# Scores one step further ahead in a decoder's self-attention, and two fp16 parts instead of three bf16 parts in its expert stage

## The chip, the cores and the metric

The kernel runs on the 8 cores of one Trainium2 chip. Each core takes 512 of the 4 x 1024 query rows (half of one batch entry) and works alone. The metric is the device time of the slowest core, in microseconds, as the median of several runs. Engines are named as in the profile: PE is TensorE (PEld its weight loads), DVE is VectorE, ACT is ScalarE, POOL is GpSimd, SP the engine that issues the transfers.

## The reference, cut to what matters

One decoder layer is computed: `x = x + self_attention(layernorm(x))`, then `x = x + cross_attention(layernorm(x), ctx)` with 77 context rows, then `x = x + experts(layernorm(x))`. The change touches the first and the last.

```python
# self-attention, 16 heads of 16 channels, 1024 keys
score = (einsum('bthd,bshd->bhts', q + u_bias, k) + rel_shift(einsum('bthd,phd->bhtp', q + v_bias, p))) / 4
ctx = einsum('bhts,bshd->bthd', softmax(score), v)
# experts: 8 heads, the 16 best of 64 + 64 keys, pairs of keys name one of 4096 experts
final_scores, pk = top_k(all_scores, 16)
hidden = gelu(einsum('btd,bthkd->bthk', x_norm, expert_down[final_idx]))
out = einsum('bthk,bthkd->btd', hidden * relu(final_scores), expert_up[final_idx])
```

## The kernel before

**Self-attention.** A core has `STEPS` = 64 steps: 16 heads times 4 tiles of 128 queries (`QTILES`). One step `s` passes over all engines. PE computes the scores of 128 queries against 1024 keys in two banks, odd and even (`scores`, L302 and L303, 8 matmuls of 512 columns, most operands split in a high and a low part). ACT copies the odd bank to SBUF (`copy_odd`, L413). DVE joins both banks and takes the row maximum (`pair_scores`, two custom instructions at L504 and the small L508 that makes `nmax`). ACT takes the exponential (`exp`, L417). PE transposes the probabilities (`transposes`, L313, two groups), ACT writes their high part in fp16 (`high`, L424) and DVE the low part (`low`, L535). PE multiplies them by the values (`context`, L330), and once in a head DVE sums the value parts (`sums`, L528 and L530), which POOL scales (`normalise`, L662 and L665).

The positional part of the scores needs for each head a rotated query: `CHUNKS` = 2 chunks of 256 queries in a head. For a chunk `g` PE makes `ps_a` (`sc_chunk`, L285), DVE multiplies it twice by the trigonometric table (`products`, L518 into r1 and L519 into r2), POOL combines them (`combine`, L640 and L642), ACT makes the high part (`uv_highs`, L430) and POOL the low part (`uv_lows`, L648). These are used one head later.

Each engine has its own written list, so the order in the loop over `s` is the order on the engine. In step `s` it is: PE `scores(s)`, `context(s-2)`, `transposes(s-1)`, and the chunk in the first two steps of a head. ACT: `copy_odd(s)`, `high(s-1)`, `exp(s)`, `uv_highs` of the chunk of the step before. DVE: `pair_scores(s)`, `sums`, `low(s-1)`, `products` of the chunk. POOL: `combine` and `uv_lows` of the chunk, `normalise`. All buffers between them (`ps_s`, `odd`, `sx`, `probs`, `ps_t`) have two places; `scores(s)` waits for `nmax` of step s-2, and the transposes of a step for the low parts of the one before. In the first three steps the projections of the values (`values`, `value_high`, `value_over`, `value_parts`) run between them, and in step 62 (`KEYS_AT`) PE projects the cross-attention's keys. SP loads each head's operands some steps ahead.

**Experts.** Four tiles `t` of 128 tokens. DVE finds the best keys and pairs (`positions`, `pair_sums`, `ranks_of_pairs`), makes one-hot tables of the picks (`look_up`, L1750 and L1752), PE transposes them and the scores (`pick_transposes`), ACT copies (`copy_picks`), DVE makes row and column numbers (`numbers`) and one-hots over the experts (`one_hots`: L1779 `colhot`, L1783 `colw` = column one-hot times each score part, L1787 `rowhot`). A quarter of the rows is made by ACT (`rows`, L1679 to L1688). PE multiplies them to a 128 x 32 weight table for each token (`weights`, L1615: one matmul for each token and score part, 8 groups of 16 tokens), ACT copies each group (L1703), POOL multiplies it by the gelu of `hidden` (`product`, L1858; the last four groups of the last tile on DVE, L1798), and PE forms the result (`result`, L1630). `gelu` of the next tile overwrites what POOL's `product` reads, so it waits for all eight of them (`gw_ready`), and it follows `copy_topf` (L1673) in ACT's list, which waits for DVE's positions of the next keys (L837). The score is split in three bf16 parts by POOL (`score_parts`, L1847 to L1851).

## Time and profile before

| | us |
|---|---|
| median of 3 runs | 578.83 (578.58 to 579.55) |
| the profiled execution's own time | 580.07 |
| its span, slowest core (core 2) | 578.3 |
| spans of the eight cores | 570.1 to 578.3 |
| self-attention loop, first to last exponential | 40.4 to 283.8 |
| cross-attention | about 290 to 378 |
| expert stage | 378 to 578.3 |

Busy times of the page: PE 493.9 us, DVE 479.3, ACT 352.7, POOL 172.7. Times in rows are microseconds from the span's start; a row of the timeline is start, duration, engine, line, operation, and in brackets the idle time before it with what ended it. Instructions overlap slightly on an engine, so the time that one costs its engine is best read as the distance between two starts. The rows are those of core 2.

### The profile page before, as it was taken

Reading aid. Unit: us, or ns where it says so; the run is one execution under the profiler, and the core shown is the slowest. Engines: PE = TensorE matmul, PEld = TensorE weight load, DVE = VectorE, ACT = ScalarE, POOL = GpSimd, SP = SyncE. Lnnn points to the kernel's source line nnn. Section 1 sums busy time; section 2 is a strip of 40 time slices with the busy share of each in tenths; the row PEclk is TensorE's granted clock in tenths of the full one; section 3 lists DMA queues with packets and bytes.
Section 4 is the critical chain, followed back from the end, with each engine's and each line's share of the span. In section 5 each row is a group of like instructions: output and inputs, shape, how many; then the busy total and the mean of one; then the engine's idle time right before and its main releaser. Section 6 shows DMA issues by size and latency. Waiting matters only on the chain. (4 is left out here: it accounts for less than half of the span.)

```text
span 578.3 us, 13392 instructions; the slowest of 8 cores (570.1 to 578.3 us)
## 1 busy us (share of the span) xinstructions
PE 493.9 (85%) x5070; PEld 414.7 (72%) x5070; DVE 479.3 (83%) x1611; ACT 352.7 (61%) x609; POOL 172.7 (30%) x216
## 2 busy tenths in 40 slices
PE   1989988988899888988788989489399999789978
PEld 1367877777777777777567968268398889679966
DVE  4668988988998888888778566689999999999860
ACT  2347778777777777777635552135963962872840
POOL 3056444433344333443262000010260161071040
PEclk9999999999999999999989796579699999979989
DMA  6433222211122222227379000000000000000000
GB/s 149 129 81 64 44 39 39 40 36 37 36 42 40 40 40 41 38 47 238 106 245 350 31 1 1 1 0 2 3 3 2 1 13 1 1 12 2 1 12 9
DMA packets 19772, 29.15 MB, mean 50 GB/s; under 512 B 6396, under 2 KB 14332, under 8 KB 19324
## 3 DMA queue, kind: packets, MB, share of 16 engines
q1 hardware_dynamic: 19708, 28.30, 19.0%
q8 instruction: 40, 0.66, 0.5%
q14 instruction: 24, 0.20, 0.1%
HBM read 18.72 MB, written 1.05 MB: 34 GB/s over the span
## 5 line engine op out<-in xcount | busy, mean ns | idle before, releaser
L302 PE MATMUL b_ps_s<-g_trig_r,b_uv 128*128 128x512 f32 x384 | 112.4, 401 | 0.6 <-DVE g_room L571 0.6
L504 DVE CUSTOM_DVE_ANT_0 b_sx<-b_ps_s,b_odd 128x512 f32<-128x512 f32 x128 | 83.0, 685 | 26.2 <-ACT b_odd L413 24.7
L424 ACT CAST b_pT<-b_ps_t 128x512 f16<-128x512 f32 x128 | 68.8, 589 | 35.2 <-PE b_ps_t L313 35.2
L417 ACT ACTIVATE b_probs<-b_sx,b_nmax 128x1024 f32<-128x1024 f32 x64 | 73.9, 1154 | 20.4 <-DVE b_nmax L508 20.4
L535 DVE TENSOR_TENSOR b_pT<-b_ps_t,b_pT 128x512 f16<-128x512 f32 x128 | 81.5, 678 | 0.1
L302 PEld LDWEIGHTS b_ps_s<-g_trig_r,b_uv 128*128 128x128 f32 x384 | 67.6, 188 | 12.1 <-DVE g_room L571 1.0
L1858 POOL TENSOR_TENSOR g_bench<-g_room,g_bench 128x512 f32<-128x512 f32 x28 | 39.5, 1443 | 105.9 <-ACT g_bench L1703 105.6
L313 PE MATMUL b_ps_t<-g_ident,b_probs 128*128 128x128 f32 x512 | 68.7, 277 | 1.4 <-DVE b_pT L535 1.3
L330 PEld LDWEIGHTS b_ps_o<-g_vr,b_pT 128*128 128x128 f16 x1024 | 29.8, 96 | 48.9 <-DVE b_pT L535 47.6
L1583 PE MATMUL f_ps_h<-g_xrT,g_dn 128*128 128x128 f32 x512 | 58.9, 276 | 2.3 <-ACT g_room L1695 2.3
L1583 PEld LDWEIGHTS f_ps_h<-g_xrT,g_dn 128*128 128x128 f32 x512 | 57.8, 192 | 3.1 <-ACT g_room L1695 2.7
L648 POOL TENSOR_TENSOR b_uv<-g_uvf,b_uv 128x512 fp32r<-128x512 f32 x32 | 41.1, 1284 | 61.4 <-ACT b_uv L430 61.4
L330 PE MATMUL b_ps_o<-g_vr,b_pT 128*128 128x49 bf16 x1024 | 36.2, 185 | 26.4 <-DVE b_pT L535 26.4
L1630 PE MATMUL f_ps_y<-g_up,g_bench 128*128 128x256 f32 x256 | 56.6, 380 | 1.2 <-issue 1.2
L1615 PE MATMUL f_ps_w<-f_colw,f_rowhot 128*128 128x32 bf16 x1536 | 41.7, 180 | 18.0 <-ACT g_bench L1703 16.6
L313 PEld LDWEIGHTS b_ps_t<-g_ident,b_probs 128*128 128x128 f32 x512 | 54.9, 140 | 2.9 <-ACT b_probs L417 2.6
L1615 PEld LDWEIGHTS f_ps_w<-f_colw,f_rowhot 128*128 128x128 bf16 x1536 | 40.7, 99 | 20.4 <-issue 19.5
L1630 PEld LDWEIGHTS f_ps_y<-g_up,g_bench 128*128 128x128 f32 x256 | 48.2, 190 | 8.0 <-issue 1.7
L303 PE MATMUL b_ps_s<-g_ks,g_qu 128*128 128x512 f32 x128 | 50.0, 391 | 0.0
L640 POOL TENSOR_TENSOR g_uvf<-g_r 128x256 f32<-128x256 f32 x32 | 23.6, 738 | 83.4 <-DVE g_r L518 83.4
L1695 ACT ACTIVATE g_room<-f_ps_h 128x512 f32<-128x512 f32 x32 | 19.7, 618 | 35.9 <-PE f_ps_h L1583 35.3
L1683 ACT ACTIVATE f_rowhot<-g_iota,f_minus_row 128x128 bf16<-128x128 bf16 x128 | 38.5, 424 | 0.1
(234 smaller groups left out, 884.9 us busy)
## 6 DMA issues: line engine op xcount, KB each, us to landing
g_ks<-g_room SPq DMA_DIRECT2D x64, 64.0 KB, 2.4
g_dn<-in_f_dnT_dram SPq DMA_DIRECT2D x1, 4096.0 KB, 18.1
g_up<-in_f_up_dram SPq DMA_DIRECT2D x1, 4096.0 KB, 29.2
g_qv<-g_km SPq DMA_DIRECT2D x64, 32.0 KB
g_bench<-in_f_wqT_dram SPq DMA_DIRECT2D x1, 2048.0 KB, 10.7
a_x<-in_x_dram SPq DMA_DIRECT2D x4, 256.0 KB, 5.1
g_qu<-g_xrT SPq DMA_DIRECT2D x32, 32.0 KB, 2.0
g_qu<-g_x SPq DMA_DIRECT2D x32, 32.0 KB, 2.0
```

Of the source, the lines that this page charges most:

```text
L302: nc.tensor.matmul(ps_s[:, s % 2, w, :], uv[:, u, pu, w, q], trig_r[:, pt, w, :], start=(n == 0), stop=False)
L303: nc.tensor.matmul(ps_s[:, s % 2, w, :], qu[:, u, q], ks[:, u, w * PAIRS:(w + 1) * PAIRS], start=False, stop=True).then_inc(ready, 1)
L313: mm = nc.tensor.transpose(ps_t[:, g, j * P:(j + 1) * P], probs[:, s % 2, (4 * g + j) * P:(4 * g + j + 1) * P], ident[:, :])
L330: mm = nc.tensor.matmul(ps_o[:, at:at + VW], pT[:, s % RING, part, j, :], vr[:, j, h, 0:VW], start=(j == 0 and part == 0), stop=(j == NT - ...
L417: nc.scalar.activation(probs[:, s % 2, :], sx[:, s % 2, :], ACT.Exp, bias=nmax[:, s % 2:s % 2 + 1]).then_inc(exp_done, 1)
L424: nc.scalar.copy(pT[:, s % RING, 0, 4 * g:4 * g + 4, :], ps_t[:, g, :].rearrange("p (j n) -> p j n", j=4)).then_inc(hi_done, 1)
L504: nc.vector.tensor_tensor_reduce(out=sx[:, s % 2, n * PAIRS:(n + 1) * PAIRS], in0=ps_s[:, s % 2, 0, :], in1=odd[:, s % 2, :], scale=SCALE, ...
L535: nc.vector.tensor_tensor(pT[:, s % RING, 1, keys_of, :], ps_t[:, g, :].rearrange("p (j n) -> p j n", j=4), pT[:, s % RING, 0, keys_of, :] ...
L648: nc.gpsimd.tensor_tensor(uv[:, h % 2, 1, :, cols], uvf[:, n, :, :], uv[:, h % 2, 0, :, cols].bitcast(F32), ALU.subtract).then_inc(uv_low, 1)
L1583: mm = nc.tensor.matmul(ps_h[:, g % 2, j * P:(j + 1) * P], dn[:, k, (4 * g + j) * P:(4 * g + j + 1) * P], xrT[:, k, t * P:(t + 1) * P], st ...
L1615: mm = nc.tensor.matmul(ps_w[:, g % 2, j * NC:(j + 1) * NC], rowhot[:, tok // PAIR, :, tok % PAIR], colw[:, n, tok // PAIR, :, tok % PAIR] ...
L1630: mm = nc.tensor.matmul(ps_y[:, 0:D], wd[:, c, :], up[:, c, :], start=(c == 0), stop=(c == NC - 1))
```

## The change

In self-attention `AV_LAG` goes from 2 to 3, and all but `scores` and `copy_odd` moves one step later against them. Step `s` is now: PE `scores(s)`, `transposes(s-2)`, `context(s-3)`, chunk. ACT `copy_odd(s)`, `high(s-2)`, `exp(s-1)`, `uv_highs`. DVE `pair_scores(s-1)`, `sums`, `low(s-2)`, one product. The two products of a chunk stand in two steps instead of one: `rotation_at` puts the first product of chunk n of head k in step 4(k-1) + 2n - 1 and the second in the step behind it, so that from step 1 on each step has one. The loop has one iteration more.

In the expert stage all 16-bit tables change from bf16 to fp16, and the score is divided by a unit (the row's largest score times 2^-14) and split in two parts instead of three (`WPARTS` 3 to 2). That adds three small DVE instructions to `ranks_of_pairs`; POOL's `score_parts` has three instructions instead of five; `total` multiplies by the unit again.

```diff
-        AV_LAG = 2
+        AV_LAG = 3
...
-            if s < AV_FIRST + QTILES:
+            if s < AV_FIRST + AV_LAG:
...
-        def chunk_due(s):
-
-            h, n = divmod(s, QTILES)
-            return (h + 1) * CHUNKS + n if n < CHUNKS and h + 1 < H else None
+        def rotation_at(g, second):
+
+            k, n = divmod(g, CHUNKS)
+            return max(0, (k - 1) * QTILES + 2 * n + second - 1)
+
+        def chunks_in(s):
+
+            return tuple(g for g in range(CHUNKS, H * CHUNKS) if rotation_at(g, 0) == s)
+
+        def products_in(s):
+
+            return tuple((g, second) for g in range(CHUNKS, H * CHUNKS) for second in range(2) if rotation_at(g, second) == s)
+
+        def rounded_in(s):
+
+            return tuple(g for g in range(CHUNKS, H * CHUNKS) if rotation_at(g, 1) + 1 == s)
...
+                if 2 <= s < STEPS + 2:
+                    transposes(s - 2, 0)
+                    transposes(s - 2, 1)
                 for n in contexts_in(s):
                     context(n)
-                if 1 <= s <= STEPS:
-                    transposes(s - 1, 0)
-                    transposes(s - 1, 1)
-                if chunk_due(s) is not None:
-                    sc_chunk(chunk_due(s))
+                for g in chunks_in(s):
+                    sc_chunk(g)
...
+                if 2 <= s < STEPS + 2:
+                    high(s - 2, 0)
+                    high(s - 2, 1)
                 if 1 <= s <= STEPS:
-                    high(s - 1, 0)
-                    high(s - 1, 1)
-                if s < STEPS:
-                    exp(s)
-                if s >= 1 and chunk_due(s - 1) is not None:
-                    uv_highs(chunk_due(s - 1))
+                    exp(s - 1)
+                for g in rounded_in(s):
+                    uv_highs(g)
...
-                if s < STEPS:
-                    pair_scores(s)
+                if 1 <= s <= STEPS:
+                    pair_scores(s - 1)
...
-                if 1 <= s <= STEPS:
-                    low(s - 1, 0)
-                    low(s - 1, 1)
-                if chunk_due(s) is not None:
-                    products(chunk_due(s))
+                if 2 <= s < STEPS + 2:
+                    low(s - 2, 0)
+                    low(s - 2, 1)
+                for g, second in products_in(s):
+                    product(g, second)
...
-                if chunk_due(s) is not None:
-                    combine(chunk_due(s))
-                    uv_lows(chunk_due(s))
+                for g in rounded_in(s):
+                    uv_lows(g)
+                for g, second in products_in(s):
+                    (combine_first, combine_second)[second](g)
...
+    nc.vector.max(most, val[:, :, 0])
...
+    TS(unit, most[:, 0:1], SCORE_UNIT, SCORE_LEAST, ALU.mult, ALU.max)
...
+    nc.vector.reciprocal(per_unit, unit)
...
-        WPARTS = 3
+        WPARTS = 2
...
-                after(nc.gpsimd.tensor_scalar(score[:, :].rearrange("p (k h) -> p h k", h=FH), val[:, :, :], 0.0, None, ALU.max))
+                after(nc.gpsimd.tensor_scalar(score[:, :].rearrange("p (k h) -> p h k", h=FH), val[:, :, :], 0.0,
+                                              per_unit[:, t:t + 1], ALU.max, ALU.mult))
                 after(copy(spart[:, 0, :], score[:, :]))
-                after(TT(score[:, :], score[:, :], spart[:, 0, :], ALU.subtract))
-                after(copy(spart[:, 1, :], score[:, :]))
-                TT(spart[:, 2, :], score[:, :], spart[:, 1, :], ALU.subtract).then_inc(spart_ready, 1)
+                TT(spart[:, 1, :], score[:, :], spart[:, 0, :], ALU.subtract).then_inc(spart_ready, 1)
```

## Rows read from the trace of the kernel before

**Rows 1.** Windows by stage: engines' busy time, instructions, granted clock, transfers.

```profile
466.00:513.00 47.00, 40.63 (x610) 38.23 (x606) 46.26 (x227) 29.38 (x57) 13.35 (x13) 0.93 0.02 5
513.00:578.30 65.30, 57.57 (x778) 53.18 (x774) 43.19 (x154) 27.64 (x55) 14.48 (x15) 0.97 0.02 6
```

**Rows 2.** Timeline of DVE in a head: start, duration, idle before.

```profile
156.85 0.48 DVE L508 SCALAR_TENSOR_TENSOR b_nmax<-b_mx,b_shift 128x1 f32<-128x1 f32 x1
...
159.54 0.69 DVE L504 CUSTOM_DVE_ANT_0 b_sx<-b_ps_s,b_odd 128x512 f32<-128x512 f32 x1 [1.01 <-ACT b_odd L413]
...
162.79 0.69 DVE L504 CUSTOM_DVE_ANT_0 b_sx<-b_ps_s,b_odd 128x512 f32<-128x512 f32 x1 [0.49 <-ACT b_odd L413]
...
164.14 0.22 DVE L508 SCALAR_TENSOR_TENSOR b_nmax<-b_mx,b_shift 128x1 f32<-128x1 f32 x1
...
165.47 0.68 DVE L518 TENSOR_TENSOR g_r<-b_ps_a,g_trig_q 128x512 f32<-128x512 f32 x1
...
166.67 0.68 DVE L504 CUSTOM_DVE_ANT_0 b_sx<-b_ps_s,b_odd 128x512 f32<-128x512 f32 x1
...
168.01 0.22 DVE L508 SCALAR_TENSOR_TENSOR b_nmax<-b_mx,b_shift 128x1 f32<-128x1 f32 x1
...
168.14 0.35 DVE L528 TENSOR_REDUCE b_ctx_sum<-b_ps_o 128x64 f32<-128x192 f32 x1
...
168.50 1.26 DVE L535 TENSOR_TENSOR b_pT<-b_ps_t,b_pT 128x512 f16<-128x512 f32 x2
```

**Rows 3.** Timeline of SP, POOL and ACT in the same head.

```profile
152.18 2.40 SPq L1968 DMA_DIRECT2D g_qv<-g_km  x4
...
154.64 1.28 POOL L648 TENSOR_TENSOR b_uv<-g_uvf,b_uv 128x512 fp32r<-128x512 f32 x1 [2.26 <-ACT b_uv L430]
...
156.58 0.74 POOL L642 TENSOR_TENSOR g_uvf<-g_r 128x256 f32<-128x256 f32 x1
...
161.14 1.15 ACT L417 ACTIVATE b_probs<-b_sx,b_nmax 128x1024 f32<-128x1024 f32 x1 [0.34 <-DVE b_nmax L508]
```

**Rows 4.** Timeline of one whole step on PE, with ACT's high parts.

```profile
163.92 0.86 PE L302 MATMUL b_ps_s<-g_trig_r,b_uv 128*128 128x512 f32 x3
...
165.76 0.57 PE L330 MATMUL b_ps_o<-g_vr,b_pT 128*128 128x49 bf16 x16
...
166.18 1.07 PE L313 MATMUL b_ps_t<-g_ident,b_probs 128*128 128x128 f32 x8
...
166.91 1.07 ACT L424 CAST b_pT<-b_ps_t 128x512 f16<-128x512 f32 x2 [0.80 <-PE b_ps_t L313]
...
167.00 0.48 PE L285 MATMUL b_ps_a<-g_qv,g_wp 128*128 128x256 f32 x2
...
167.32 0.85 PE L302 MATMUL b_ps_s<-g_trig_r,b_uv 128*128 128x512 f32 x3
```

**Rows 5.** Timeline of DVE: the second step's first join.

```profile
42.38 0.68 DVE L504 CUSTOM_DVE_ANT_0 b_sx<-b_ps_s,b_odd 128x512 f32<-128x512 f32 x1
```

**Rows 6.** Line L508 alone: min/median/max ns, first and last start.

```profile
L508 DVE SCALAR_TENSOR_TENSOR b_nmax<-b_mx,b_shift x64: 218/220/500, 39.7 to 283.4; 128x1 f32<-128x1 f32 x64
```

**Rows 7.** Timeline between the third and the fourth expert tile.

```profile
493.02 0.23 ACT L1679 ACTIVATE f_minus_row<-f_row 128x32 f32<-128x32 bf16 x1 [3.05 <-DVE f_row L1761]
...
503.74 3.50 DVE L1783 TENSOR_TENSOR f_colw<-f_colhot,f_wpart 128x2048 bf16<-128x2048 bf16 x3
...
507.77 11.44 POOL L1858 TENSOR_TENSOR g_bench<-g_room,g_bench 128x512 f32<-128x512 f32 x8 [26.03 <-ACT g_bench L1703]
...
518.71 1.33 ACT L1673 CAST f_topf<-g_topi 128x256 bf16<-128x256 uint32 x1 [1.81 <-DVE g_topi L837]
```

**Rows 8.** Timeline of the last tile's end.

```profile
552.42 8.00 PE L1615 MATMUL f_ps_w<-f_colw,f_rowhot 128*128 128x32 bf16 x288 [2.71 <-ACT g_bench L1703]
...
555.11 1.08 ACT L1703 COPY g_bench<-f_ps_w 128x512 f32<-128x512 f32 x1 [0.19 <-PE f_ps_w L1615]
...
561.58 14.05 PE L1630 MATMUL f_ps_y<-g_up,g_bench 128*128 128x256 f32 x64 [1.15 <-issue]
```

More of the change, by code:

```diff
@@ L46 @@
 PAIR = 2
+SCORE_UNIT, SCORE_LEAST = 2.0 ** -14, 1e-30
 PARTS_Q = (0, 0, 1, 1)
@@ L509, in pair_scores, with product @@
                                                in1=shift[:, :], op0=ALU.max, op1=ALU.subtract, reverse1=True).then_inc(nmax_ready, 1)
-            def products(g):
-                n = g % CHUNKS
-                cols = slice(n * QT, (n + 1) * QT)
+            def product(g, second):
+                cols = slice(g % CHUNKS * QT, (g % CHUNKS + 1) * QT)
                 dve.wait_ge(a_ready, g + 1)
                 if g >= 1:
-                    dve.wait_ge(uv_ready, 2 * g)
-                nc.vector.tensor_tensor(r1[:, :, :], ps_a[:, :, :], trig_q[:, 0:2, cols], ALU.mult).then_inc(rot_done, 1)
-                nc.vector.tensor_tensor(r2[:, :, :], ps_a[:, :, :], trig_q[:, 1:3, cols], ALU.mult).then_inc(rot_done, 1)
+                    dve.wait_ge(uv_ready, 2 * g + second - 1)
+                nc.vector.tensor_tensor((r1, r2)[second][:, :, :], ps_a[:, :, :], trig_q[:, second:second + 2, cols],
+                                        ALU.mult).then_inc(rot_done, 1)
             def sums(h):
@@ L606, in _ @@
             dve.wait_ge(tq_in, 16)
-            products(0)
+            product(0, 0)
+            product(0, 1)
             unit_low(5)
-            products(1)
+            product(1, 0)
+            product(1, 1)
             unit_low(6)
@@ L633, in _, with combine_first @@
         def _(pool):
-            def combine(g):
+            def combine_first(g):
                 n = g % CHUNKS
@@ L680, in _ @@
             for g in range(CHUNKS):
-                combine(g)
+                combine_first(g)
+                combine_second(g)
                 uv_lows(g)
@@ L859, in best_sums, with ranks_of_pairs @@
     return last
-def ranks_of_pairs(nc, then, cand, val, cf, ab, val_ready):
+def ranks_of_pairs(nc, then, cand, val, cf, ab, val_ready, most, unit, per_unit):
     TS, STT = nc.vector.tensor_scalar, nc.vector.scalar_tensor_tensor
@@ L1486, in experts @@
         y = sb("f_y", [P, D])
-        identb = sb("f_identb", [P, P], BF16)
-        topf = sb("f_topf", [P, 2, K, FH], BF16)
+        identb = sb("f_identb", [P, P], FP16)
+        topf = sb("f_topf", [P, 2, K, FH], FP16)
         cf = sb("f_cf", [P, 8, FH * K])
-        ab = sb("f_ab", [P, 2, FH * K], BF16)
+        ab = sb("f_ab", [P, 2, FH * K], FP16)
         score = sb("f_score", [P, FH * K])
-        spart = sb("f_spart", [P, 3, FH * K], BF16)
+        spart = sb("f_spart", [P, 2, FH * K], FP16)
+        most = sb("f_most", [P, 8])
+        unit = sb("f_unit", [P, QTILES])
+        per_unit = sb("f_per_unit", [P, QTILES])
         minus_row = sb("f_minus_row", [P, P // 4])
-        hi = sb("f_hi", [P, P], BF16)
-        col = sb("f_col", [P, P], BF16)
-        pickT = sb("f_pickT", [P, 2, P], BF16)
-        row = sb("f_row", [P, P], BF16)
-        wpart = sb("f_wpart", [P, 3, P], BF16)
-        rowhot = sb("f_rowhot", [P, P // PAIR, P, PAIR], BF16)
-        colhot = sb("f_colhot", [P, P // PAIR, NC, PAIR], BF16)
-        eq1 = bench[:, NC * P:].bitcast(BF16).rearrange("p (j n) -> p j n", j=K)
-        eq = (cf[:, :, :].rearrange("p a n -> p (a n)").bitcast(BF16).rearrange("p (j n) -> p j n", j=K), eq1)
-        colw = sb("f_colw", [P, 3, P // PAIR, NC, PAIR], BF16)
+        hi = sb("f_hi", [P, P], FP16)
+        col = sb("f_col", [P, P], FP16)
+        pickT = sb("f_pickT", [P, 2, P], FP16)
+        row = sb("f_row", [P, P], FP16)
+        wpart = sb("f_wpart", [P, 2, P], FP16)
+        rowhot = sb("f_rowhot", [P, P // PAIR, P, PAIR], FP16)
+        colhot = sb("f_colhot", [P, P // PAIR, NC, PAIR], FP16)
+        eq1 = bench[:, NC * P:].bitcast(FP16).rearrange("p (j n) -> p j n", j=K)
+        eq = (cf[:, :, :].rearrange("p a n -> p (a n)").bitcast(FP16).rearrange("p (j n) -> p j n", j=K), eq1)
+        colw = sb("f_colw", [P, 2, P // PAIR, NC, PAIR], FP16)
         gel = room.rearrange("p (c n) -> p c n", n=P)
@@ L1512, in experts @@
         ps_y = pb("f_ps_y", [P, HALF])
[L1513 removed]
+        ps_p = ps_w[:, 0, P:3 * P].bitcast(FP16)
         ps_k = (ps_x[:, 0:P], ps_w[:, 0, 0:P])
@@ L1805, in total @@
                 dve.wait_ge(y_ready, t + 1)
-                TT(y[:, :], ps_y[:, 0:D], x2[:, t, :], ALU.add).then_inc(y_done, 1)
+                STT(out=y[:, :], in0=ps_y[:, 0:D], scalar=unit[:, t:t + 1], in1=x2[:, t, :], op0=ALU.mult, op1=ALU.add).then_inc(y_done, 1)
             dve.wait_ge(tables_in, TABLES * 16)
@@ L1817, in _ @@
                     then(best_sums(nc, cand, val), carry=True)
-                ranks_of_pairs(nc, then, cand, val, cf, ab, val_ready)
+                ranks_of_pairs(nc, then, cand, val, cf, ab, val_ready, most[:, :], unit[:, t:t + 1], per_unit[:, t:t + 1])
                 look_up(t)
```

15 lines of the change are left out of this document (8 added, 7 removed).

## The prediction

> **What bounds the kernel now.** I read the page first: PE and DVE are both busy for 83 to 85% of the span, so the share of busy time decides nothing, and each stage is read by its timeline. The table by stage shows the expert stage: in the third tile's 47.0 us DVE is busy for 46.26, in the last tile's 65.3 us PE is for 57.57 and DVE for 43.19 [rows 1]. So DVE sets the first three tiles, PE the last one.
>
> In the self-attention loop DVE's timeline is the one to read. From one `nmax` to the next, with no idle time between, it is 168.01 - 164.14 = 3.87 us, and two products of 0.60 each are in it ((166.67 - 165.47)/2) [rows 2]. A step without products is thus 2.67, and the head's `sums` put 0.36 between L528 and the low part that follows (168.50 - 168.14). The work of a head on DVE is 4 x 2.67 + 4 x 0.60 + 0.36 = 13.44 us. The loop's 64 `nmax` start from 39.7 to 283.4, 63 steps of 3.87, or 15.5 a head [rows 6]. The 2 us between are mostly these: DVE idle for 1.01 and 0.49, both times until ACT has copied the odd bank; and one `nmax` of 0.48 instead of 0.22 [rows 2].
>
> The idle time comes from a chain. In the two steps with products DVE sets the pace (3.87). In the others it is exp, copy of the odd bank, two joins, `nmax`, next exp: from exp at 161.14 [rows 3] to the end of `nmax` at 164.36 [rows 2] and some 0.1 more, 3.3 us, and longer by a `uv_highs` in one of them. A step costs the larger of the two, and since products come in pairs, DVE is overfull in two steps and starved in two.
>
> **The attention part.** It removes the link from `copy_odd(s)` to `pair_scores` of the same step: the joins of step s-1 find their odd bank copied an iteration ago. And it spreads the products, one to each step: DVE's work is then 2.67 + 0.60 = 3.27 in each, 3.63 with `sums`. Nothing is removed from any engine.
>
> What else could be late? I follow one iteration from the start of `nmax(s-1)` at 0. PE starts `scores(s+1)` at about 0.3. It needs 1.84 for them (163.92 to 165.76), 0.42 for a context, 0.82 for the transposes, 0.32 for a chunk, in every second step (differences of starts in [rows 4]): 3.24 on average, 12.96 a head, under DVE's 13.44. The first transposes start at 2.14, the first high part 0.73 later (166.18 to 166.91) and takes 0.58, so DVE can start `low0(s-1)` at 3.5. It wants it at 3.27 + 0.14 = 3.41. The 0.1 is not lost each time: this path spans two steps, 3.5 + 1.19 + 0.60 + 1.34 = 6.63, or 3.32 a step. In the step with `sums` it is longer, since PE's context now stands behind the transposes: 2.14 + 0.82 + 0.42 + 0.2 = 3.6, then sums 0.36 and 3.13 to the second next `nmax`, 7.07 for two steps. A head by this path is 6.63 + 7.07 = 13.7 instead of 13.44. ACT has four kinds of work in a step, about 1.1 + 0.5 + 1.0 + 0.3 = 2.9, and covers itself.
>
> POOL is the third. The 0.48 us `nmax` starts 0.27 after L642 and ends at 157.33, where L642 ends (157.32): it waited for POOL [rows 2, 3]. The Trainium skill (SBUF — State Buffer, "Who interferes with whom") says that VectorE's second port pair is shared with GpSimd and that the loser blocks for a whole instruction; the trace agrees here. In the new order `uv_highs` follows exp(s-1), and L648 (1.28 us) starts about 2.06 after `nmax(s-1)` and ends at 3.34, just where the next `nmax` stands (3.27), with the combine of 0.74 right behind it. If `nmax` slips in between, it costs 0.1; if it misses the gap, 0.7. This happens in two steps of a head. I take 0.1 each: 13.7 + 0.2 = 13.9 us a head. Bounds: 13.44 (DVE alone) and 13.7 + 1.4 = 15.1.
>
> The start costs. The first joins now stand behind a value step and two products, where the second joins stand before, at 42.38 [rows 5], so `nmax(0)` comes at 42.38 + 1.34 = 43.7 instead of 39.7 [rows 6]. Carried on by hand: value step (with a wait of 0.5), product and joins put `nmax(1)` at 46.9; the last value step waits for PE until about 49.1, then 0.6 + 1.3 + 0.6 + 1.3 puts `nmax(2)` at 52.9; low parts, product and joins give `nmax(3)` at 56.2. From there 15 heads of 13.9 are 208.5. In the last head PE projects the keys in iteration 62 as before, and no products are left, together +0.9. The last `nmax` then starts at 56.2 + 208.5 + 0.9 = 265.6 instead of 283.4: **17.8 us** (bounds: 15 x 13.44 gives 258.7, 24.7 less; 15 x 15.1 gives 283.6, nothing). The drain behind it keeps its order.
>
> SP's queue: four transfers take 2.40 us to issue [rows 3], a head's 13 about 8. A rotation's operands are needed one step earlier than before, six steps (20 us) behind their trigger; the cross-attention's 14 loads have seven steps (24 us) for a head's last eight and their own issue, 13 us, and the landing. I cost both at nothing; if a head's load came late PE would wait for it, by about the 2.4 us of one load.
>
> **The expert part.** DVE saves one of three L1783 in each half: 3.50/3 = 1.17, twice a tile, 2.34 [rows 7]. The three small instructions of `ranks_of_pairs` are not in the trace; between 0.14 (start to start of L508) and 0.22 each [rows 2], 0.4 to 0.7 a tile; I take 0.4, as they stand between others. The 16-bit work keeps its durations (fp16 is as wide as bf16). POOL's two removed instructions are off the path.
>
> Not all of this arrives. The last tile starts with gelu, which waits for two things that come nearly together: DVE's positions (ACT's copy at 518.71) and POOL's eight products, 507.77 + 11.44 = 519.21 [rows 7]. The first gains 3 x (2.34 - 0.4) = 5.8. The second hangs on the row numbers of tile 2: ACT's rows start at 493.02, POOL's first product 14.75 later, its eighth another 11.44 [rows 7], and none of this gets shorter. Those row numbers gain only two `colw` savings less three groups of small instructions: 4.7 - 1.2 = 3.5. So the last tile starts **3.5** earlier, and POOL takes over as what comes last. Inside the last tile PE sets the time (hidden, a quarter of a result, picks), with 0.1 less for the narrower copy of the parts. At its end six groups go from PE to ACT and back: 1.33 us each (8.00/6), 0.87 with two parts; then the copy of 1.08 sets the pace, and 561.58 - 552.42 = 9.2 becomes about 7.6, **1.6** less [rows 8]. Together 3.5 + 0.1 + 1.6 = 5.2.
>
> The granted clock falls to 1.2 GHz for some microseconds behind each stretch in which PE waits for one-hots (0.93 and 0.97 are means over such dips) [rows 1]. PE now waits slightly longer there, and a dip could reach into `hidden` or the last result. I take 0.2 off: **5.0 us** (bounds 2 and 7.5, the latter if all of 5.8 arrived).
>
> **Sum.** 17.8 + 5.0 = 22.8. Against the profiled execution: 580.1 - 22.8 = 557.3, of which 1.8 lie outside the span (580.07 - 578.3). The profiled run lay 1.2 above the median of 578.83, so the forecast for the median is **556.0 us**.
>
> **Rivals.** *The change lands, but something near DVE fills the gap* (PE at 13.0 a head with half a microsecond more a step in its waits, or `nmax` missing POOL's gap each time). For: both PE and POOL come within 0.2 us of DVE by the sums above. Against: PE waits of this kind are already in the trace's step of 3.87 and don't show. A head of 15.1 gives nothing, so 578.8 - 5.0 = 574. Chance 0.2.
>
> *Slower: the port.* If the order locks in so that each `nmax` starts just behind a POOL instruction, it waits 1.28 twice and 0.74 twice a head [rows 3], 4.0 us. Then a head is 13.7 + 4.0 = 17.7, the last `nmax` starts at 57.1 + 15 x 17.7 = 322.6, 39 later, and the time is 578.8 + 39 - 5 = 613. It decides from 1.7 us of wait a head on: (283.4 + 5.0 - 57.1)/15 = 15.4 a head breaks even. For: it is seen today, by 0.26 [rows 2]. Against: the gap above, and DVE's delay moves POOL's trigger with it. Chance 0.05.
>
> *Slower: fp16 rows at fp32 speed.* No DVE instruction with fp16 on all sides is in the trace. The products with fp32 take 0.60 us for 512 elements [rows 2], 2.4 for 2048, where bf16 needs 1.17: +1.2 on some 14 units a tile would be +17 us a tile, 60 in all: 634. The Trainium skill (VectorE: DVE Perf Modes, "What auto-detection actually checks") asks for tensors of 16 bits and step one, not for bf16; by that rule this case doesn't occur, and no row here shows it. Chance 0.02.
>
> *No effect*: a head of about 15.4, chance 0.02 within 0.2%.
>
> *Faster still*: DVE alone at 13.44 and the whole expert gain: 578.8 - 24.7 - 6 = 548. Chance 0.05 for below that.
>
> **How the numbers follow.** My forecast has 0.66, in 549 to 563. With 0.05 below 548 and the first rival's 0.2 spread from 563 to 574, I set the range to 548 to 569, which leaves out 0.05 below and about 0.15 above. 0.2% of the time, 1.2 us, is about what a measurement of this kernel tells from no change. Faster: 0.66 + 0.05 + 0.2 = 0.91; same 0.02; slower 0.07.
>
> **What the profile after would show.** DVE in the loop without the waits for `b_odd`, 13.7 to 14 us a head, first to last exponential about 222 us instead of 243. `nmax` means below 0.35 us. In the experts the ACT copy of `topf` no longer waiting just ahead of the fourth gelu, but gelu waiting for POOL's `g_bench`; L1783 x16. I would be wrong if DVE waits for `hi_done` (the high parts) or PE shows new idle time before L302, if L508 grows, or if L1750 to L1787 are longer than before.

## The result and the profile after

| | before | changed |
|---|---|---|
| median of 4 runs each, one chip | 578.71 us (578.13 to 579.55) | 563.05 us (561.19 to 563.25) |
| profiled execution, own time / span | 580.07 / 578.3 | 563.09 / 561.3 (core 3) |
| start of `nmax`, first and last | 39.7 and 283.4 | 44.6 and 271.9 |
| cross-attention behind it | 94.7 | 93.1 |
| expert stage (start of DVE's first to start of its last instruction) | 197.6 | 193.6 |

The ratio is 0.9721, with a 95% interval of 0.9697 to 0.9745. The forecast was 556.0 with a range of 548 to 569: the sign and the range held, and 7 of the 22.8 us of gain did not come. One thing is needed to read what follows: in some executions a die has a lower granted clock and takes longer; the medians here leave these out, and since the first eight experiments had few others (the kernel before, beside them, has medians of 593 and 596 us over all of its executions), these eight are compared by stages alone, and what was expected of their whole times stays untested.

In the loop there is one row to compare with [rows 6], the maximum that is now at L521, in the slowest core:

```profile
L521 DVE SCALAR_TENSOR_TENSOR b_nmax<-b_mx,b_shift x64: 219/222/718, 44.6 to 271.9; 128x1 f32<-128x1 f32 x64
```

The first comes 4.9 us later than before and the last 11.5 earlier, so the loop itself is 16.4 shorter. The longest single one has grown from 500 to 718 ns. The chain of waits of [rows 2] is gone: DVE waits for the odd bank nowhere. This is a whole head on DVE in the changed kernel (start, duration, idle time before; only L521, the two low parts L547 and the sums L540 are kept), 14.37 us from 149.96 to 164.33 where [rows 2] stand for 15.4:

```profile
149.96 0.26 DVE L521 SCALAR_TENSOR_TENSOR b_nmax<-b_mx,b_shift 128x1 f32<-128x1 f32 x1
...
153.89 0.22 DVE L521 SCALAR_TENSOR_TENSOR b_nmax<-b_mx,b_shift 128x1 f32<-128x1 f32 x1
154.03 1.28 DVE L547 TENSOR_TENSOR b_pT<-b_ps_t,b_pT 128x512 f16<-128x512 f32 x2
...
157.16 0.72 DVE L521 SCALAR_TENSOR_TENSOR b_nmax<-b_mx,b_shift 128x1 f32<-128x1 f32 x1
157.80 1.28 DVE L547 TENSOR_TENSOR b_pT<-b_ps_t,b_pT 128x512 f16<-128x512 f32 x2
...
160.93 0.22 DVE L521 SCALAR_TENSOR_TENSOR b_nmax<-b_mx,b_shift 128x1 f32<-128x1 f32 x1
161.19 1.29 DVE L547 TENSOR_TENSOR b_pT<-b_ps_t,b_pT 128x512 f16<-128x512 f32 x2
...
164.33 0.26 DVE L521 SCALAR_TENSOR_TENSOR b_nmax<-b_mx,b_shift 128x1 f32<-128x1 f32 x1
164.78 0.36 DVE L540 TENSOR_REDUCE b_ctx_sum<-b_ps_o 128x64 f32<-128x192 f32 x1 [0.20 <-PE b_ps_o L343]
```

The four steps take 3.93 (from 149.96 to 153.89, with the sums), 3.27, 3.77 and 3.40. DVE's own work is 3.27 in each and 0.36 more with the sums. So 0.50 is lost in the step at 157.16, 0.13 at 160.93 (the low part starts 0.26 behind the start of the maximum, not 0.14) and 0.30 in the step with the sums, 0.20 of it a marked wait for PE's context. Together 0.93 us a head. The late low part at 161.19 waits for ACT. This row holds the two high parts of that step, 0.59 each and slightly overlapping, so the first one ends at 161.16:

```profile
160.57 1.08 ACT L437 CAST b_pT<-b_ps_t 128x512 f16<-128x512 f32 x2 [0.82 <-PE b_ps_t L326]
```

POOL's timeline of the same stretch says what the 0.72 is:

```profile
155.89 1.28 POOL L665 TENSOR_TENSOR b_uv<-g_uvf,b_uv 128x512 fp32r<-128x512 f32 x1 [1.80 <-ACT b_uv L443]
157.14 0.72 POOL L654 TENSOR_TENSOR g_uvf<-g_r 128x256 f32<-128x256 f32 x1
...
163.28 1.28 POOL L665 TENSOR_TENSOR b_uv<-g_uvf,b_uv 128x512 fp32r<-128x512 f32 x1 [2.79 <-ACT b_uv L443]
164.53 0.72 POOL L654 TENSOR_TENSOR g_uvf<-g_r 128x256 f32<-128x256 f32 x1
```

The maximum at 157.16 is issued when L665 ends (157.17) and L654 has just started (157.14), and it ends with L654, 157.88 against 157.86. The one at 164.33 meets the end of the second L665 (164.56) and is done in 0.26, although L654 has begun by then, at 164.53. It is the same handover of POOL without a gap, met 0.2 us earlier.

In the experts these rows answer to [rows 7, 8]:

```profile
477.09 0.23 ACT L1704 ACTIVATE f_minus_row<-f_row 128x32 f32<-128x32 f16 x1 [3.85 <-DVE f_row L1786]
...
478.73 2.36 DVE L1808 TENSOR_TENSOR f_colw<-f_colhot,f_wpart 128x2048 f16<-128x2048 f16 x2
...
491.88 10.63 POOL L1882 TENSOR_TENSOR g_bench<-g_room,g_bench 128x512 f32<-128x512 f32 x8 [26.81 <-ACT g_bench L1728]
...
500.56 1.35 ACT L1698 CAST f_topf<-g_topi 128x256 f16<-128x256 uint32 x1 [1.22 <-DVE g_topi L856]
...
502.55 1.09 ACT L1720 ACTIVATE g_room<-f_ps_h 128x512 f32<-128x512 f32 x2 [0.64 <-POOL g_bench L1882]
...
535.06 1.85 PE L1640 MATMUL f_ps_w<-f_colw,f_rowhot 128*128 128x32 f16 x64 [3.52 <-ACT g_bench L1728]
...
542.75 15.77 PE L1655 MATMUL f_ps_y<-g_up,g_bench 128*128 128x256 f32 x64 [1.15 <-issue]
```

L1808 costs 1.18 for each 128x2048 of fp16, as bf16 did. The fourth gelu (L1720) now waits for POOL's products and not for the copy ahead of it: 491.88 + 10.63 = 502.51. The six groups at the end take 542.75 - 535.06 = 7.7 us, where [rows 8] show 9.2. But the last result takes 15.77 instead of 14.05. The windows show the granted clock there; the columns are as in [rows 1], and the second fence is core 1 of the same execution:

```profile
536.00:540.00 4.00, 3.18 (x112) 3.02 (x111) 1.61 (x2) 1.97 (x2) 4.00 (x4) 0.50 0.01 4
540.00:544.00 4.00, 2.85 (x59) 2.55 (x56) 2.44 (x3) 0.00 (x0) 0.02 (x1) 0.50 0.01 4
```

```profile
540.00:544.00 4.00, 4.00 (x21) 3.51 (x20) 0.00 (x0) 0.00 (x0) 0.00 (x0) 1.00 0.00 0
```

At 0.50 the granted clock is 1.2 GHz. In core 3 it stays there into the result, in core 1 it is back at 2.4 GHz when the result begins (538.04), and that result takes 14.05. The kernel before has a dip at this place too: in its core 2 the mean granted clock is 0.69 from 552 to 556, 0.88 from 556 to 560 and 1.00 from 560 on, and the result begins at 561.58. Before the change all eight cores show 14.05; now four of eight take 15.7 to 16.9.

### The profile page after: what moved, and what is told of

It reads as the page before. It is cut to its first block and busy times, and to the rows that moved or that the text cites. A ratio compares the mean times of both kernels' runs of the same rounds, so it can differ in the third digit from the quotient of the medians.

```text
span 561.3 us, 12388 instructions; the slowest of 8 cores (554.8 to 561.3 us)
## 1 busy us (share of the span) xinstructions
PE 486.5 (87%) x4554; PEld 416.7 (74%) x4554; DVE 475.1 (85%) x1615; ACT 351.7 (63%) x609; POOL 166.4 (30%) x208
## 5 line engine op out<-in xcount | busy, mean ns | idle before, releaser
L315 PE MATMUL b_ps_s<-g_trig_r,b_uv 128*128 128x512 f32 x384 | 113.9, 405 | 10.2 <-DVE b_nmax L521 9.5
L437 ACT CAST b_pT<-b_ps_t 128x512 f16<-128x512 f32 x128 | 68.9, 590 | 38.4 <-PE b_ps_t L326 38.4
L547 DVE TENSOR_TENSOR b_pT<-b_ps_t,b_pT 128x512 f16<-128x512 f32 x128 | 81.7, 679 | 3.1 <-ACT b_pT L437 2.6
L326 PE MATMUL b_ps_t<-g_ident,b_probs 128*128 128x128 f32 x512 | 67.3, 275 | 2.9 <-ACT b_probs L430 2.9
L326 PEld LDWEIGHTS b_ps_t<-g_ident,b_probs 128*128 128x128 f32 x512 | 60.2, 141 | 11.6 <-ACT b_probs L430 3.5
L1882 POOL TENSOR_TENSOR g_bench<-g_room,g_bench 128x512 f32<-128x512 f32 x28 | 35.8, 1320 | 109.3 <-ACT g_bench L1728 109.3
L665 POOL TENSOR_TENSOR b_uv<-g_uvf,b_uv 128x512 fp32r<-128x512 f32 x32 | 41.0, 1280 | 68.1 <-ACT b_uv L443 68.1
L1655 PE MATMUL f_ps_y<-g_up,g_bench 128*128 128x256 f32 x256 | 58.3, 388 | 1.2 <-issue 1.2
L1640 PE MATMUL f_ps_w<-f_colw,f_rowhot 128*128 128x32 f16 x1024 | 29.4, 181 | 24.3 <-ACT g_bench L1728 23.6
L1640 PEld LDWEIGHTS f_ps_w<-f_colw,f_rowhot 128*128 128x128 f16 x1024 | 28.2, 100 | 26.6 <-issue 16.0
L530 DVE TENSOR_TENSOR g_r<-b_ps_a,g_trig_q 128x512 f32<-128x512 f32 x64 | 43.2, 679 | 0.0
L1720 ACT ACTIVATE g_room<-f_ps_h 128x512 f32<-128x512 f32 x32 | 19.1, 601 | 37.1 <-PE f_ps_h L1608 34.8
L426 ACT COPY b_odd<-b_ps_s 128x512 f32<-128x512 f32 x64 | 37.6, 588 | 4.6 <-PE b_ps_s L316 3.2
L1708 ACT ACTIVATE f_rowhot<-g_iota,f_minus_row 128x128 f16<-128x128 f16 x128 | 38.7, 425 | 0.1
```

The source lines that it names most:

```text
L315: nc.tensor.matmul(ps_s[:, s % 2, w, :], uv[:, u, pu, w, q], trig_r[:, pt, w, :], start=(n == 0), stop=False)
L326: mm = nc.tensor.transpose(ps_t[:, g, j * P:(j + 1) * P], probs[:, s % 2, (4 * g + j) * P:(4 * g + j + 1) * P], ident[:, :])
L437: nc.scalar.copy(pT[:, s % RING, 0, 4 * g:4 * g + 4, :], ps_t[:, g, :].rearrange("p (j n) -> p j n", j=4)).then_inc(hi_done, 1)
L547: nc.vector.tensor_tensor(pT[:, s % RING, 1, keys_of, :], ps_t[:, g, :].rearrange("p (j n) -> p j n", j=4), pT[:, s % RING, 0, keys_of, :] ...
L1640: mm = nc.tensor.matmul(ps_w[:, g % 2, j * NC:(j + 1) * NC], rowhot[:, tok // PAIR, :, tok % PAIR], colw[:, n, tok // PAIR, :, tok % PAIR] ...
L1655: mm = nc.tensor.matmul(ps_y[:, 0:D], wd[:, c, :], up[:, c, :], start=(c == 0), stop=(c == NC - 1))
```

## The experiments

The table holds the stages of each profile, as medians over the cores (for the experts, of a die or a chip whose granted clock was about 0.92 or more; empty where none is given). A head is the distance from a maximum to the fourth behind it, in the middle of the loop.

| kernel | first `nmax` | last `nmax` | head | experts |
|---|---|---|---|---|
| before | 38.6 | 282.5 | 15.36 | 197.6 |
| changed | 42.3 | 269.8 | 14.36 | 192.9 |
| attention_only | 42.4 | 269.8 | 14.36 | 197.4 |
| experts_only | 38.3 | 281.9 | 15.36 | 193.2 |
| lag_only | 42.1 | 276.6 | 14.91 | |
| spread_only | 38.1 | 266.1 | 14.22 | |
| pool_gap | 42.0 | 264.6 | 13.97 | |
| sums_late | 42.6 | 267.8 | 14.20 | |
| all_three | 38.2 | 261.7 | 13.81 | |
| spread_uv | 38.0 | 260.1 | 13.80 | 193.2 |
| spread_uv_again | 38.4 | 260.4 | 13.80 | 194.1 |
| changed_again | 42.4 | 269.8 | 14.36 | 193.4 |
| one_part | 42.8 | 270.2 | 14.36 | 191.9 |
| uv_before | 38.5 | 277.0 | 14.93 | 197.5 |

### The two halves

**attention_only** has the changed self-attention and the expert stage of before; **experts_only** the reverse.

```diff
 attention_only (and bf16 tables, no unit; otherwise the changed kernel)
-        WPARTS = 2
+        WPARTS = 3
 experts_only (and fp16 tables, the unit; otherwise the kernel before)
-        WPARTS = 3
+        WPARTS = 2
```

> The self-attention of the changed kernel with the expert stage of the one before. My theory: the two parts of the change don't touch each other, so this has the whole gain of the loop (last nmax some 12 us earlier, heads of 14.4 us instead of 15.4) and none of the 4 to 5 us of the expert stage: 567 to 568 us. Rival: the loop's gain is partly lost or made in later stages (TensorE's clock, transfers that start at another moment), then the sum of the two halves misses the 15.7 us of the whole by more than 2 us.

> The expert stage of the changed kernel with the self-attention of the one before. My theory: 4 to 5 us faster than before, 574 us, the expert stage (first to last DVE instruction) 193 to 194 us instead of 197 to 198. Rival (each saving of DVE arrives, 4 x 1.9 = 7.6 us and the end's 1.6): 570 us.

The attention half gives the whole 12.7 us at the last maximum and nothing in the experts (197.4 where before has 197.6); the expert half gives 4.4 in the experts and nothing in the loop. Cross-attention is 91 to 93 us in all of them. The halves add, and neither needs the other.

### The attention's two parts

**lag_only** keeps the later order of the change and puts both products of a chunk into one step again. **spread_only** keeps the spread products and goes back to the earlier order (`AV_LAG` 2, DVE's `pair_scores` in the step of its `copy_odd`).

```diff
 lag_only: as the changed kernel, but
-            return max(0, (k - 1) * QTILES + 2 * n + second - 1)
+            return (k - 1) * QTILES + n
 spread_only: as the changed kernel, but
-        AV_LAG = 3
+        AV_LAG = 2
...
-                if 1 <= s <= STEPS:
-                    pair_scores(s - 1)
+                if s < STEPS:
+                    pair_scores(s)
...
-                    low(s - 2, 0)
-                    low(s - 2, 1)
+                    low(s - 1, 0)
+                    low(s - 1, 1)
```

> The changed kernel, but both products of a chunk stand in one step as before (steps 0 and 1 of a head), so that only the lag is changed. My theory: DVE has 3.87 us in two steps and 2.67 in two, and the short ones can't be shorter than the path over PE's scores (3.3 us), so a head is 2 x 3.87 + 2 x 3.3 + 0.36 = 14.8 us and a little more where nmax waits for POOL: some 15.0, the loop 235 us, the whole some 571 us. Rival (the extra lag alone gives DVE its work without idle time, the spreading is needless): heads of 14.4 as in the changed kernel, 563 us.

> The changed kernel with the lag of the one before: scores, joins and exp of a step in the same iteration, transposes and high and low parts one behind; only the products stand one to a step. My theory: the chain exp, copy of the odd bank, joins, nmax bounds each step at 3.3 us, at 3.8 with the rounding of the rotation in between (two steps of a head), DVE's 3.27 fits beneath it: heads of 14.3 to 14.7 us, without the 4 us that the changed kernel loses at the start: 560 to 564 us, about as fast as the whole change. Rival (the link from the odd copy to the joins is what costs, spreading the products changes nothing without the lag): heads of 15.2 and more, 572 us.

The longer lead alone gives a head of 14.91 and starts the loop as late as the changed kernel. Its new waits are those that the prediction named as signs of a failure (engine, tile, line and releaser: us in total, times, longest), here in core 6:

```profile
PE b_ps_s L315 <- DVE b_nmax L521: 17.6, 28, 1.1
...
DVE b_pT L547 <- ACT b_pT L437: 9.5, 27, 0.7
```

Spreading the products alone gives 14.22, better than both together, and keeps the early start: its last maximum is at 266.1, 3.7 us ahead of the changed kernel. So the lead of one more step, the first thing in the change's name, cost the kernel its 4 us at the start, and on top of the spread products it gave nothing net. By itself it is worth something: lag_only has its last maximum at 276.6 where before has 282.5. In spread_only every maximum in the middle of the loop takes 0.22: two in a head are issued while POOL works, both about 0.2 us before the end of its operation, which costs them nothing. What is left of waits is the old one, in core 4:

```profile
151.74 0.68 DVE L530 TENSOR_TENSOR g_r<-b_ps_a,g_trig_q 128x512 f32<-128x512 f32 x1
151.77 0.61 ACT L443 CAST b_uv<-g_uvf 128x512 fp32r<-128x512 f32 x1
...
152.27 0.59 ACT L426 COPY b_odd<-b_ps_s 128x512 f32<-128x512 f32 x1
...
152.90 0.69 DVE L517 CUSTOM_DVE_ANT_0 b_sx<-b_ps_s,b_odd 128x512 f32<-128x512 f32 x1 [0.48 <-ACT b_odd L426]
```

ACT does the high part of the rotated queries first (151.77) and then the copy for which DVE stands. L443 is needed by nobody that soon. This row led to spread_uv below. The lead does take these waits away, 0.48 and 0.15 a head; in the changed kernel the long maximum (0.50) and the context (0.30) cost more than that.

### What the head of 14.36 consists of

**pool_gap** makes POOL's first combine wait for its own low part of the chunk before, so that POOL leaves a gap between the two. **sums_late** moves DVE's sums behind the two low parts. **all_three** has both, and the first pair of scores one iteration earlier.

```diff
 pool_gap
-                    pool.wait_ge(uv_low, g - CHUNKS + 1)
+                    pool.wait_ge(uv_low, g)
 sums_late
-                if s < STEPS + AV_LAG - 1:
-                    for h in sums_in(s):
-                        sums(h)
                 if 2 <= s < STEPS + 2:
                     low(s - 2, 0)
                     low(s - 2, 1)
+                if s < STEPS + AV_LAG - 1:
+                    for h in sums_in(s):
+                        sums(h)
 all_three: both, and
-                if 1 <= s <= STEPS:
+                if s == 0:
+                    pair_scores(0)
+                if 2 <= s <= STEPS:
                     pair_scores(s - 1)
```

> The changed kernel, but POOL's sum of a chunk's first product waits until POOL's own low part of the chunk before has fully ended, so that the two 128x512 and 128x256 operations no longer follow each other without a gap. In the changed kernel DVE's maximum, which has both operands in SBUF and normally takes 0.22 us, takes 0.70 to 0.72 us in one step in four, when it is issued within 0.05 us of the moment at which POOL goes from one of these operations to the next, and ends with the second. Theory (the port is handed over only where POOL leaves a gap): that step's maximum falls to about 0.25 us, a head from 14.36 to 13.9 us, first to last maximum from 227.4 to about 220, and the kernel is 7 us faster than the changed one. Rival 1 (the maximum loses to whatever POOL operation is queued, gap or not): the 0.70 us stay and so does the loop. Rival 2 (the maximum meets POOL's next operation elsewhere): the loop changes by less than 3 us.

> The changed kernel, but DVE makes the context sums of a finished head behind the two low parts of the step and not ahead of them. In the changed kernel DVE stands 0.2 us before each of them for TensorE's context and the sums start 0.46 us after the maximum starts where other steps have 0.13. Theory (this wait is on the path of the head): the wait is gone and a head takes 14.36 - 0.33 = 14.0 us, first to last maximum 5 us less than 227.4. It also moves the maxima of the head against POOL's operations: if the step of 0.70 us then falls elsewhere the change is 0 or up to 12 us. Rival (TensorE and not DVE sets the head's length): no change of the loop.

> The changed kernel with POOL's gap, with the sums behind the low parts, and with DVE's first pair of scores in iteration 0 instead of 1. Theory: a head at DVE's own work, 13.5 us (0.5 and 0.33 us less than 14.36), first to last maximum 227.4 - 15 x 0.83 = 215 us; first maximum 2 to 3 us earlier than the changed kernel's 41 to 45; cross attention and experts as in the changed kernel; together 13 to 15 us faster than it, about 549. Rival (TensorE or ScalarE takes over once DVE has no waits): a head stays at 14.0 or more and the gain is under 8 us.

In pool_gap the long maximum is gone. These are DVE and then POOL at the same place of a head, in core 0:

```profile
153.04 0.22 DVE L521 SCALAR_TENSOR_TENSOR b_nmax<-b_mx,b_shift 128x1 f32<-128x1 f32 x1
153.37 1.29 DVE L547 TENSOR_TENSOR b_pT<-b_ps_t,b_pT 128x512 f16<-128x512 f32 x2
```

```profile
151.76 1.28 POOL L665 TENSOR_TENSOR b_uv<-g_uvf,b_uv 128x512 fp32r<-128x512 f32 x1 [1.79 <-ACT b_uv L443]
153.13 0.73 POOL L654 TENSOR_TENSOR g_uvf<-g_r 128x256 f32<-128x256 f32 x1
```

POOL leaves 0.09 us between the two (153.04 to 153.13), DVE's maximum is issued in it and takes 0.22 though L654 starts while it runs. A head falls by 0.39 and the last maximum comes 5.2 us earlier. It is now 1.5 us ahead of spread_only's (264.6 against 266.1), so once this meeting is out of the way the lead pays for its start by a little. Of the 0.50 in this step 0.2 stays, since the low part now starts 0.33 behind the start of the maximum, not 0.14; the 0.13 of the step at 160.93 went too. The low part waits for ACT's first high part, which `low` needs; it is the first 0.59 of this row and ends at 153.33:

```profile
152.75 1.07 ACT L437 CAST b_pT<-b_ps_t 128x512 f16<-128x512 f32 x2 [0.58 <-PE b_ps_t L326]
```

So the long maximum is shown to be the meeting with two operations that follow each other without a gap. The 7 us that were expected of it were too many, since behind it stands the path over PE and ACT that the prediction had counted. A gap is what this maximum needs, but not every one: the maximum at 164.33 above got its turn between two operations without a gap, having been issued 0.2 us before the first one ended.

sums_late gives 0.16 a head and 2.0 us, not 5: the marked wait for the context is gone, and the low part that now stands first starts 0.28 behind the start of the maximum, again as ACT's high part ends (in core 5, 162.54 behind 162.51). The three edits together give 13.81, 0.55 less than the changed kernel, as the first two do one by one (0.39 and 0.16). The earlier first pair brings the first maximum from 42.3 to 38.2, but of that only about 0.5 reaches the last one: 264.6 - 261.7 = 2.9, and 15 heads of 0.16 are 2.4 of it. The second maximum comes at 45.4, and at 45.2 in pool_gap: it stands behind the value steps in either order. So all_three has its last maximum 8.1 us ahead of the changed kernel, where 13 to 15 had been expected; between its rival (14.0 or more) and the theory (13.5) a head of 13.8 fell in the middle.

### The order of one instruction

**spread_uv** is spread_only with `uv_highs` behind the copy of the odd scores. **uv_before** is the kernel before the change with this one edit (there with `chunk_due(s - 2)` for `rounded_in(s - 1)`).

```diff
                 if s < STEPS:
                     copy_odd(s)
+                for g in rounded_in(s - 1):
+                    uv_highs(g)
...
                 if s < STEPS:
                     exp(s)
-                for g in rounded_in(s):
-                    uv_highs(g)
```

> The kernel with the rotation spread over the steps and the expert stage of the change, but the scores no further ahead than before the change; and ScalarE's high part of the rotated queries (0.61 us) issued behind the copy of the odd scores and not ahead of it. Without this edit its head takes 14.22 us: two steps of 3.27 us and two of 3.84, in which DVE stands 0.48 and 0.15 us for the odd scores, since ScalarE does the high part first; its maxima all take 0.22 us and its first maximum comes at 37.6 to 39.3 us (41 to 45 in the changed kernel). Theory (the extra lead of the scores is not needed; the wait that it was to remove is ScalarE's order within a step): the waits go, a head takes 13.5 to 13.7 us, first to last maximum 227.9 - 15 x 0.6 = 218 to 219, last maximum at 256 to 258 against 268 to 272, and the kernel is 12 us faster than the changed one, about 551. Rival 1 (the chain maximum, exponentials, transposes, low parts of one step needs the longer lead): DVE then waits for the high parts instead, and the head stays at 14.0 us or more. Rival 2 (a maximum now meets POOL's handover): one or two maxima of 0.7 us a head, 14.2 to 14.7 us.

> The kernel before the change, with one edit: ScalarE's high part of the rotated queries (0.61 us) behind the copy of the odd scores and not ahead of it. Before, DVE stands 1.0 us for the odd scores in the step in which ScalarE does that part first and 0.5 us in the next; a head takes 15.36 us. Theory (half of the longer wait is this order): the 1.0 us falls to about 0.4, a head takes 14.8 us, first to last maximum from 243.7 to 235, the kernel 8 us faster than before, which is half of what the changed attention gives, from the order of two lines. Rival 1 (two rotation products in one step are what makes the wait, and the order only moves it): less than 3 us. Rival 2 (the maximum meets POOL elsewhere): between -2 and +4 us on top.

> The same kernel as spread_uv, timed again beside the changed kernel on one chip. Its profile had a head of 13.80 us and its last maximum at 258.8 to 262.5 us, against 14.36 us and 268.3 to 272.2 in the changed kernel; that should show as 7 to 11 us less than the changed kernel in the comparison with the kernel before: about 552 where the changed kernel takes 561 to 563.

> The changed kernel as it is, to stand beside the other three on one chip: 561 to 563 us, heads of 14.36 us, cross attention 90 to 94 us and expert stage 191 to 194 us on cores at a granted clock of 0.92 or more.

In spread_uv DVE waits for the odd bank nowhere in the middle of the loop and a head takes 13.80. Its last maximum is at 260.1, where 256 to 258 had been expected. What keeps the head from 13.5 is the second rival, in a milder form. ACT, POOL and DVE in core 5 of spread_uv_again:

```profile
178.05 0.59 ACT L426 COPY b_odd<-b_ps_s 128x512 f32<-128x512 f32 x1
178.52 0.64 ACT L443 CAST b_uv<-g_uvf 128x512 fp32r<-128x512 f32 x1
```

```profile
179.23 1.29 POOL L665 TENSOR_TENSOR b_uv<-g_uvf,b_uv 128x512 fp32r<-128x512 f32 x1 [2.99 <-ACT b_uv L443]
180.48 0.74 POOL L654 TENSOR_TENSOR g_uvf<-g_r 128x256 f32<-128x256 f32 x1
```

```profile
180.02 0.52 DVE L521 SCALAR_TENSOR_TENSOR b_nmax<-b_mx,b_shift 128x1 f32<-128x1 f32 x1
```

L665 starts 0.5 later than it would with L443 first, and the maximum issued at 180.02 ends at 180.54, where L665 does (180.52): it waits 0.30 for the rest of one POOL operation, once a head. 13.44 + 0.30 leaves 0.06.

The whole kernel, timed beside the changed one on the same chip:

| kernel | median us | ratio to before | 95% interval |
|---|---|---|---|
| before | 579.55 | | |
| spread_uv_again | 551.82 | 0.9534 | 0.9493 to 0.9574 |
| changed_again | 563.54 | 0.9693 | 0.963 to 0.9757 |
| one_part | 561.96 | 0.9699 | 0.9641 to 0.9757 |
| uv_before | 572.49 | 0.987 | 0.9811 to 0.9929 |

So the version without the longer lead beats the changed kernel by 9 to 12 us (11.7 between the medians, 9.2 by the ratios), of which 9.4 stand at the last maximum (269.8 against 260.4). uv_before shows that the one edit gives about 7 us without anything else, 5.5 of it at the last maximum (282.5 to 277.0), and a head of 14.93 instead of 15.36; 8 us and 14.8 had been expected. From 50 to 265 us the waits for the odd bank fall from 20.3 us in 28 (core 2 before, the longest 1.0) to 13.9 in 29 (here in core 3):

```profile
DVE b_sx L504 <- ACT b_odd L413: 13.9, 29, 0.5
```

### POOL as what the last expert tile waits for

**one_part** leaves the low part of the scores out of the experts' weights.

```diff
-        WPARTS = 2
+        WPARTS = 1
```

> The changed kernel with one fp16 part of the scores in the experts' weights instead of two: the low part is left out, so a third step of the same kind as the change's (from three parts to two) is taken. It leaves out one 128x2048 product of DVE (1.17 us) a tile and the matmuls of that part. Theory (from the second tile on, POOL's products of 8 and 10.6 us gate the experts and not DVE): the expert stage shortens by only 2 to 3 us against the changed kernel's 191 to 194, nearly all of it behind the last tile's gelu. Rival (each tile waits for DVE's or TensorE's count of operations): 7 us or more.

The expert stage is 1.5 us shorter than that of changed_again, less than even the theory said and far from the rival's 7. In core 6 ACT waits for POOL before the fourth gelu, 2.49 us where changed_again waits 0.63:

```profile
501.01 1.09 ACT L1720 ACTIVATE g_room<-f_ps_h 128x512 f32<-128x512 f32 x2 [2.49 <-POOL g_bench L1882]
...
540.12 16.94 PE L1655 MATMUL f_ps_y<-g_up,g_bench 128*128 128x256 f32 x64 [1.24 <-issue]
```

Counted from the start of the expert stage, as the median of the cores, the gelu starts 136.4 us in (137.3 in changed_again) and the last result 175.5 (177.5). So 0.9 comes ahead of the last tile and 1.1 inside it. Then the lower clock takes a part back. With one part the last result takes 15.6 to 16.9 us in all eight cores; with two parts 15.7 to 16.9 in four of eight (the changed kernel) and 15.9 to 16.2 in five of eight (changed_again), and 14.05 in the rest; with three parts (before, uv_before, attention_only) 14.05 in all twenty-four.

## Why the prediction was right, and where it was off

**The account.** The profiled execution was to lose 22.8 us and lost 17.0. The last maximum came at 271.9 instead of 265.6 (6.3 short), the experts gave 4.0 instead of 5.0 (1.0 short), and cross-attention was 1.6 shorter in the core that was slowest this time, which is luck (its median over the cores did not move: 91.1 and 91.6). That is the 5.8; the other 1.2 of the 7.0 is the step from the profiled execution to the median, which this time was nothing (563.09 and 563.05).

**The wait removed.** Right: no wait for `b_odd` in the middle of the loop, fp16 as fast as bf16, no load late. DVE took over as what sets the loop, at 3.27 in a plain step, to the hundredth. But two of the signs that the prediction named for being wrong did show. PE has new idle time before its scores, here in core 3 (in core 2 of the kernel before there is no such wait), and the maximum grew, as a mean from 0.274 to 0.336 us. PE's idle time is a wait for DVE's maximum and so goes with DVE setting the pace; the grown maximum is the miss.

```profile
PE b_ps_s L315 <- DVE b_nmax L521: 9.2, 27, 0.7
```

**The head: mis-sized.** This is the step that failed. It was put at 13.9 = 13.44 + 0.26 for the path + 0.2 for the port, and is 14.37. The path costs 0.43 (0.30 in the step with sums, 0.13 in another, where the low part starts 0.03 behind the end of ACT's high part), 0.17 more than was said and in the places that were named. The port costs 0.50, not 0.2. The prediction saw the gap behind L665 and gave it 0.1 if met and 0.7 if missed, "in two steps of a head". In one step it is met at 0.26, in the other it is missed, every time, at 0.72. Twelve heads from the tenth maximum to the 58th take 172.4, so 0.47 too little in each of them is 5.6 of the 6.3 us. pool_gap shows the cause: with a gap of 0.09 us between the two POOL operations the same maximum takes 0.22, and a head 0.39 less. The test that was written down, a mean of L521 below 0.35, could not catch this: the mean is 0.336.

**The start: right in size.** 43.7 for the first maximum and 56.2 for the fourth; 44.6 and 56.5 were measured in core 3, and over all cores the first moved by 3.7 where 4.0 was worked out. What the prediction didn't ask is whether this cost buys anything. In the changed kernel it does not: spread_only has a shorter head without it, and spread_uv the same head (13.80) as the best version with it (13.81, all_three). The prediction laid the wait to a chain that only a longer lead could cut; half of the longer wait was the order of `uv_highs` and `copy_odd` on ACT ("longer by a `uv_highs` in one of them", it says itself), and with the products spread as well the rest went too (spread_uv).

**The experts.** The fourth gelu was to start 3.5 earlier, with POOL taking over, and the end to be 1.7 shorter. Counted from the stage's start it came 4.0 earlier (137.5 against 141.5) and the result another 1.8. The handover to POOL is shown by the row and by one_part. ACT's rows of the third tile came 2.8 earlier instead of 3.5, and the eight products took 10.63 instead of 11.44, which made up for it. The last term was mis-sized: 0.2 for a dip of the clock, which cost 1.7 in this core and nothing in four others. That a dip could reach into the last result was foreseen.

**The rivals.** The gap being filled (574) happened to a half: "`nmax` missing POOL's gap each time" became one miss of two. The port as the rival on the other side has it (1.28 twice and 0.74 twice a head) did not occur in any of the twelve kernels; the largest port loss of a head in the middle of the loop was 0.72 + 0.26 - 0.44 = 0.54 in the changed kernel and 0.80 + 0.30 - 0.44 = 0.66 in lag_only. The rival of slow fp16 did not occur either; its price was added up wrongly, as 14 units of 1.2 in four tiles are 67 and not 60.

## What to carry to other kernels

Before giving a chain a longer lead, look at what the late engine did just before the instruction that is waited for: moving one 0.6 us operation behind it gave about 7 us by itself, and with the work spread evenly over the steps it made the longer lead needless. A lead has its price at the start of the loop, and it has to be earned by every head. And where a small instruction of DVE is timed against back-to-back operations of POOL, write down each meeting of a period with its place: here 0.26 or 0.72 us hung on 0.2 us of timing or on a gap of a tenth of a microsecond on POOL.

## What the runs showed of the hardware that was not expected

**Which of POOL's operations DVE waits for is decided in the last tenths of a microsecond.** The maximum, a 128x1 operation of DVE with all operands in SBUF, takes 0.22 us alone. Issued 0.5 or 0.2 us before the end of a POOL operation it takes 0.52 (spread_uv_again) and 0.26 (changed): it ends 0.02 to 0.03 us behind that operation, although the next one follows without a gap. Issued as one operation ends and the next has begun, it waits for the whole next one and takes 0.72 (changed); in lag_only 0.79, issued 0.09 us before the end of L654 at 152.40. This is core 3 there:

```profile
152.31 0.79 DVE L521 SCALAR_TENSOR_TENSOR b_nmax<-b_mx,b_shift 128x1 f32<-128x1 f32 x1
```

```profile
151.67 0.73 POOL L654 TENSOR_TENSOR g_uvf<-g_r 128x256 f32<-128x256 f32 x1
152.35 0.73 POOL L659 TENSOR_TENSOR g_uvf<-g_r 128x256 f32<-128x256 f32 x1
```

With a gap of 0.09 us between the two operations (pool_gap) the maximum issued as the first one ends takes 0.22. The Trainium skill (SBUF — State Buffer, "Who interferes with whom") says that the loser waits for the winner's whole instruction; the rows agree, and add that the instruction waited for can be the next one.

**Less work for TensorE went with a lower clock behind it.** As the weights went from three parts to two and to one, the last result, 64 matmuls that were not touched, went from 14.05 us in all cores to 14.05 or 15.7 to 16.9, and to 15.6 to 16.9 in all: where it was longer the granted clock stood at 0.50 when it began. PE was idle for 2.7 us before the last weights with three parts, 3.5 with two (before 535.06) and 4.25 with one, and from there to the result it was 9.2, 7.7 and 6.7 us. With three parts the clock was back at 1.00 in every core before the result began. With two, two of the four late cores of the changed kernel had it back in between and lost it again just before the result. How much of this the longer idle time does, and how much the shorter stretch behind it, no run separates. As a mean over the cores the last result takes 16.2 in one_part against 15.3 in changed_again, which gives back 0.9 of the 2.0 us that the third step had saved by then.
